# Both directions' value rows as two column tiles ahead of the folds, three fold banks, 8-row constants, first logits in halves

**Profile.** The page is one execution under the profiler, slowest core; times in us unless marked ns, Lnnn a source line. Parts: engine busy times, 40 slices in busy tenths (PEclk is TensorE's granted clock), DMA queues, the critical chain, the costliest instruction groups (busy, mean ns, idle before and its releaser), DMA issues.

```text
span 313.3 us, 6550 instructions
## 1 busy us (share of the span) xinstructions
PE 302.4 (97%) x2618; PEld 276.1 (88%) x2618; DVE 256.1 (82%) x471; ACT 139.2 (44%) x252; POOL 78.3 (25%) x74
## 2 busy tenths in 40 slices
PE   8899899999999999999999999999999999999983
PEld 4787869779999999999999999999999999999971
DVE  6866897797969896989698978988798878884985
ACT  4761551461726262635344353626262617271342
POOL 3019300053034402431161205330443035303000
PEclk9999999999999999999999999999999999999998
DMA  7999035021623170408050805061604341301003
GB/s 221 392 395 383 13 136 183 14 77 66 252 88 115 67 254 34 169 3 314 3 204 3 294 24 201 2 244 74 196 8 176 142 143 61 126 13 67 2 1 134
DMA packets 15553, 41.46 MB, mean 132 GB/s; under 512 B 1922, under 2 KB 2210, under 8 KB 15523
## 3 DMA queue, kind: packets, MB, share of 16 engines
q1 hardware_dynamic: 15522, 41.05, 36.5%
HBM read 32.48 MB, written 8.39 MB: 130 GB/s over the span
## 4 chain that ended last, share of the span: by engine, by line
PE 88%; DVE 5%; DMA 2%; ACT 1%; issue 1%; SPq 1%; DVEq 0%; ACTq 0%
PE lgP L284 41%; PE sP L284 34%; PE trP L377 8%; PE trP L284 5%; DMA xT<-in_xT 2%; PE trP L366 1%; DVE keyblk L965 1%; DVE den L855 1%; ACT xh L560 1%; DVE area_a L765 1%; SPq L215 1%; DVE mx L838 0%; ACT rs_junk L568 0%; DVE sl L759 0%; ACT area_c L583 0%
## 5 line engine op out<-in xcount | busy, mean ns | idle before, releaser
L284 PE MATMUL lgP<-t_hi,sh 128*128 128x304 f32 x256 | 67.5, 333 | 0.3 <-DVE sl L759 0.3
L284 PE MATMUL sP<-xh,w_hi 128*128 128x256 f32 x256 | 62.8, 283 | 0.8 <-ACT xh L560 0.8
L284 PE MATMUL sP<-xh,w_lo 128*128 128x256 f32 x256 | 62.7, 283 | 0.0
L284 PE MATMUL lgP<-t_lo,sh 128*128 128x304 f32 x256 | 59.7, 302 | 0.0
L284 PE MATMUL lgP<-t_hi,sl 128*128 128x304 f32 x256 | 59.5, 301 | 0.0
L575 ACT ACTIVATE sh<-sP 128x512 fp32r<-128x512 f32 x32 | 18.9, 597 | 85.6 <-PE sP L284 83.8
L583 ACT ACTIVATE area_c<-trP 106x512 f32<-106x512 f32 x64 | 36.4, 596 | 39.8 <-PE trP L377 39.8
L284 PEld LDWEIGHTS sP<-xh,w_hi 128*128 128x128 f32 x256 | 49.0, 191 | 1.4 <-ACT xh L560 1.3
L284 PEld LDWEIGHTS sP<-xh,w_lo 128*128 128x128 f32 x256 | 49.0, 192 | 0.1
L284 PEld LDWEIGHTS lgP<-t_hi,sh 128*128 128x128 f32 x256 | 40.8, 189 | 7.9 <-issue 6.6
L284 PEld LDWEIGHTS lgP<-t_lo,sh 128*128 128x128 f32 x256 | 43.0, 188 | 0.0
(11 more groups left out here) (139 smaller groups left out, 448.6 us busy)
## 6 DMA issues: line engine op xcount, KB each, us to landing
out<-area_c SPq DMA_DIRECT2D x32, 256.0 KB, 2.5
adj_sb<-in_adj SPq DMA_DIRECT2D x8, 880.0 KB, 6.4
xT<-in_xT SPq DMA_DIRECT2D x11, 512.0 KB, 4.2
xn<-in_xn SPq DMA_DIRECT2D x8, 512.0 KB, 7.2
area_b<-in_xn SPq DMA_DIRECT2D x8, 512.0 KB, 4.7
area_b<-in_xT SPq DMA_DIRECT2D x5, 512.0 KB, 4.8
area_c<-in_wkT SPq DMA_DIRECT2D x8, 256.0 KB, 7.2
area_b<-in_wq SPq DMA_DIRECT2D x8, 256.0 KB, 8.9
```

What stands on the lines that cost most here:

```text
L284: return nc.tensor.matmul(o, a, b, start=start, stop=stop, skip_group_check=True)
```

**Old kernel.**

| What | Value |
|---|---|
| Median of three runs | 315.22 us (314.45 to 315.71) |
| The profiled execution, its own time | 315.85 us |
| Its span | 313.3 us |
| TensorE matmul busy | 302.4 us (97%) |
| VectorE busy | 256.1 us (82%) |
| ScalarE busy | 139.2 us (44%) |
| GpSimd busy | 78.3 us (25%) |
| Chain that ended last | TensorE 88%, VectorE 5% |
| DMA, mean | 132 GB/s |
| Granted TensorE clock, mean | 0.995 |

**Computes.**

```python
def _gat_attention(self_feat, cond_adj, label_bias, Wq, bq, Wk, bk, Wout, bout):
    kv = self_feat[:, :20]
    qh = (self_feat @ Wq.T + bq).reshape(B, N, H, dh)
    kh = (kv @ Wk.T + bk).reshape(B, ng, H, dh)
    aff = jnp.einsum('bnhd,bmhd->bnhm', qh, kh) * (1.0 / np.sqrt(dh))
    aff = jnp.where(cond_adj[:, :, None, :] > 0, aff, NEG) + label_bias[:, :, None, :]
    w = jax.nn.softmax(aff, axis=-1)
    out_t = jnp.einsum('bnhm,bmf->bnhf', w, kv)
    out = jnp.einsum('bnhf,hgf->bnhg', out_t, Wout) + bout.reshape(H, F // H)
    return out.reshape(B, N, F)

q_exp = jnp.where((v.sum(-1) == 0)[..., None], 0.0, q[:, None, :])
self_feat = jnp.concatenate([v, q_exp], axis=-1) @ W_self.T + b_self
output = self_feat
for d in range(2):
    A = adj_f if d == 0 else jnp.swapaxes(adj_f, 1, 2)
    A = A[:, :, :20, :]
    output = output + _gat_attention(self_feat, A.sum(-1), A @ w_bias + b_bias, Wq[d], bq[d], ...)
return v + jax.nn.relu(output)
```

**Patch.** The value rows of both directions are computed together before the folds, in one PSUM bank: direction 0 in rows 0 to 39, direction 1 in rows 64 to 103. One ScalarE copy of 104 rows takes them out ahead of the fifth fold's. The folds use three banks, since the fourth holds the value rows. The constants are computed in 8 PSUM rows. The first tile's logits run half by half: half 0 after the folds, half 1 around and behind the constants of batch 0. Supergroup 0 has a softmax for each tile instead of one for both. VectorE computes the first six labels of the first edge bias ahead of the keys, and all eleven labels of the second in supergroup 1; the two additions of `crow` move from VectorE to GpSimd. The sync queue loads the adjacency and Wout ahead of Wq, and copies the value rows to `vt` before its wait on the last fold.

```diff
-        foldP = [lgP[:, 1, :], lgP[:, 0, :], trP[:, 1, :], trP[:, 0, :]]
-        valP = [lgP[:, 1, :], trP[:, 0, :]]
+        foldP = [lgP[:, 1, :], trP[:, 0, :], trP[:, 1, :]]
...
+            sp.dma_start(adj_sb[:, :, :, :], adj[0]).then_inc(adj_in, 16)
+            for d in range(ND):
+                sp.dma_start(wo_raw[:, d, :, :], woT[d].rearrange("(c p) n -> p c n", p=P)).then_inc(wo_in[d], 16)
             for c in CHUNKS:
                 for d in range(ND):
                     sp.dma_start(wq_raw[:, d, c, :], wq[d, c * P:(c + 1) * P, :]).then_inc(wq_in[c], 16)
-            sp.dma_start(adj_sb[:, :, :, :], adj[0]).then_inc(adj_in, 16)
-            sp.dma_start(xn_sb[0], xn[0]).then_inc(xn_in[0], 16)
             sp.wait_ge(bout_zeroed, 1)
             sp.dma_start(bout_sb[1:2, :, :], bout).then_inc(bout_in, 16)
-            for d in range(ND):
-                sp.dma_start(wo_raw[:, d, :, :], woT[d].rearrange("(c p) n -> p c n", p=P)).then_inc(wo_in[d], 16)
-            sp.wait_ge(fold_done, NFOLD)
-            sp.dma_start(xn_sb[1], xn[1]).then_inc(xn_in[1], 16)
-            sp.dma_start(xT_sb[2], xT[2]).then_inc(xT_in[2], 16)
-
-            sp.wait_ge(cond_ready, 1)
-            sp.wait_ge(vb_step, L)
-            sp.dma_start(adj_sb[:, :, :, :], adj[1]).then_inc(adj_in, 16)
-            sp.wait_ge(rowsum_ready, 2)
-            sp.dma_start(xn_sb[0], xn[2]).then_inc(xn_in[0], 16)
+            sp.dma_start(xn_sb[0], xn[0]).then_inc(xn_in[0], 16)
...
+            sp.wait_ge(v_ready, 1)
             for d in range(ND):
-                sp.wait_ge(v_ready, d + 1)
                 for r in range(2):
                     for b in range(B):
                         sp.dma_start(vt[r * WB + d * NG:r * WB + (d + 1) * NG, b, :],
-                                     rows_a[b * NG:(b + 1) * NG, d, r * NBLK * DH:(r + 1) * NBLK * DH])\
+                                     rows_a[d * VR + b * NG:d * VR + (b + 1) * NG, 0,
+                                            r * NBLK * DH:(r + 1) * NBLK * DH])\
                             .then_inc(vt_in, 16)
+            sp.wait_ge(fold_done, NFOLD)
+            sp.dma_start(xn_sb[1], xn[1]).then_inc(xn_in[1], 16)
+            sp.dma_start(xT_sb[2], xT[2]).then_inc(xT_in[2], 16)
...
+            def first_logits(h, first, end):
+
+                for c in range(first, end):
+                    if h == 0 and c % 2 == 0:
+                        pe.wait_ge(sl_ready, c // 2 + 1)
+                    for a, m in ((sh, t_hi), (sh, t_lo), (sl, t_hi)):
+                        mm(lgP[:, h, 0:HALFK], a[:, c, 0:P], m[:, 0, c, h * HALFK:(h + 1) * HALFK],
+                           c == 0 and a is sh and m is t_hi, False)
...
-                o = trP[0:VK, e, 0:HALFK]
+                o = trP[0:QW, e, 0:HALFK]
...
-            def value_rows(d):
-
-                pe.wait_ge(wo_in[d], 16)
+            def value_rows():
+
                 for c in range(KC):
-                    last = mm(valP[d][0:N20, :], s20T[:, c, :], wo_raw[:, d, c, :], c == 0, c == KC - 1)
+                    for d in range(ND):
+                        if c == 0:
+                            pe.wait_ge(wo_in[d], 16)
+                        last = mm(lgP[d * VR:d * VR + N20, 0, :], s20T[:, c, :], wo_raw[:, d, c, :], c == 0, c == KC - 1)
...
+            pe.wait_ge(krow_ready, ND)
+            value_rows()
...
-                if n >= 4:
-                    pe.wait_ge(fold_hi, n - 3)
-                    pe.wait_ge(fold_lo, n - 3)
+                if n >= NFB:
+                    pe.wait_ge(fold_hi, n - NFB + 1)
+                    pe.wait_ge(fold_lo, n - NFB + 1)
...
-            pe.wait_ge(fold_hi, NFOLD - 3)
-            pe.wait_ge(fold_lo, NFOLD - 3)
-            value_rows(0)
+            pe.wait_ge(fold_hi, NFOLD // 2)
+            pe.wait_ge(fold_lo, NFOLD // 2)
+            pe.wait_ge(v_ready, 1)
+            first_logits(0, 0, KC)
             pe.wait_ge(fold_hi, NFOLD)
             pe.wait_ge(fold_lo, NFOLD)
             pe.wait_ge(cst2_step, 2)
             pe.wait_ge(bq_ready, 1)
             consts(0, 0)
             consts(0, 1)
-            pe.wait_ge(v_ready, 1)
-
-            for g in range(NSG):
+            first_logits(1, 0, KC // 2)
+            pe.wait_ge(gc_ready, 2)
+            turn_edges(0)
+            first_logits(1, KC // 2, KC)
+            edges(0)
+            consts(1, 0)
+            logits(1, 0, KC)
+            edges(1)
+            consts(1, 1)
+
+            for g in range(1, NSG):
                 logits(2 * g, 0, KC - 1)
-                if g == 0:
...
+                if n == KC:
+                    act.wait_ge(v_done, 1)
+                    act.wait_ge(k_done, 1)
+                    nc.scalar.activation(rows_a[0:VR + N20, 0, :], lgP[0:VR + N20, 0, :], ACT.Copy).then_inc(v_ready, 1)
...
+            edges_out(0)
+            row_sums(1)
+            consts_hi(1, 0)
+            exponentials(1, 0, 1)
+            self_hi(1, 0)
+            self_hi(1, 1)
+            consts_hi(1, 1)
+            exponentials(2, 1, 2)
+            edges_out(1)
...
-            def shift(n, first, end):
-
-                dve.wait_ge(base_set, min(n, NSG))
-                dve.wait_ge(masked, (n - 1) * 2 + 2 if n <= NSG - 1 else NT - 2 + end)
+            def shift(n, first, end, tiles):
+
+                dve.wait_ge(base_set, (tiles + 1) // 2)
+                dve.wait_ge(masked, tiles)
...
+            edge_bias(0, 0, 6)
...
-            edge_bias(0, 0, L)
+            edge_bias(0, 6, L)
             dve.wait_ge(vbn_set, 2)
             edge_rows(0)
             row_flags(0)
-            dve.wait_ge(bout_in, 16)
-            dve.wait_ge(crow_ready, 1)
-            nc.vector.tensor_tensor(crow[:, :], crow[:, :], bout_sb[:, 0, :], ALU.add).then_inc(crow_ready, 1)
-            dve.wait_ge(crow_ready, 2)
-            nc.vector.tensor_tensor(crow[:, :], crow[:, :], bout_sb[:, 1, :], ALU.add).then_inc(crow_ready, 1)
...
+            first_keys(0)
+            mask(0)
+            shift(1, 0, 1, 1)
+            consts_lo(1, 0)
+            zero_flags(0)
+            total(1, 0, 1)
+            weigh(1, 0, 1)
+            mask(1)
+            self_lo(1, 0)
+            self_lo(1, 1)
+            shift(2, 1, 2, 2)
+            row_flags(1)
+            consts_lo(1, 1)
+            total(2, 1, 2)
+            weigh(2, 1, 2)
+
+            for g in range(1, NSG - 1):
                 n = g // 2 + 1
-                more = n < NGR
                 first_keys(g)
                 mask(2 * g)
-                if more:
-                    edge_bias(n, *((0, 6) if g % 2 == 0 else (6, L)))
+                if n < NGR:
+                    edge_bias(n, 6 if g % 2 == 1 and g > 1 else 0, L if g % 2 == 1 else 6)
                     if g % 2 == 1:
                         edge_rows(n)
                         edge_cap(n)
-                if g == 0:
-                    consts_lo(1, 0)
-                if g == NSG - 1:
-                    break
-                if g >= 1:
-                    finish(g - 1)
+                finish(g - 1)
                 mask(2 * g + 1)
-                shift(g + 1, 0, 2)
+                shift(g + 2, 0, 2, 2 * g + 2)
                 row_flags(g + 1)
                 zero_flags(g)
                 self_lo(g + 1, 0)
-                if g == 0:
-                    consts_lo(1, 1)
-                total(g + 1, 0, 2)
+                total(g + 2, 0, 2)
                 self_lo(g + 1, 1)
-                weigh(g + 1, 0, 2)
-
-            shift(NSG, 0, 1)
+                weigh(g + 2, 0, 2)
...
+            pool.wait_ge(bout_in, 16)
+            for d in range(ND):
+                pool.wait_ge(crow_ready, d + 1)
+                nc.gpsimd.tensor_tensor(crow[:, :], crow[:, :], bout_sb[:, d, :], ALU.add).then_inc(crow_ready, 1)
...
```

More of the change, by code:

```diff
@@ L40 @@
 VK = CR + 2 * CN
+QW = 2 * CN
+VR = 64
 NEG = -9000000000000000.0
@@ L139, in build @@
         cst = sb("cst", [P, KC, B, 2])
-        cst2 = sb("cst2", [P, KC, B, VK], F32R)
-        bq_st = sb("bq_st", [P, ND * KC, VK])
+        cst2 = sb("cst2", [P, KC, B, QW], F32R)
+        bq_st = sb("bq_st", [P, ND * KC, QW])
         bk_s = sb("bk_s", [P, ND * KC])
@@ L145, in build @@
         rep_f = sb("rep_f", [P, HK])
+        gc_rows = rep_f[0:QW, :].rearrange("p (e n) -> p e n", e=2)
         keys_sb = sb("keys_sb", [P, ND * KC, B, NG])
         base0 = sb("base0", [P, 2, TPG, ND])
-        rows_a = sb("rows_a", [2 * NV, ND, F])
+        rows_a = sb("rows_a", [P, ND, F])
         crow = sb("crow", [B + 1, F])
@@ L200, in build @@
         WARM = 3
+        NFB = len(foldP)
         CHUNKS = (0, 2, 1, 3)
@@ L226, in _ @@
                     sp.dma_start(wq_raw[:, d, c, :], wq[d, c * P:(c + 1) * P, :]).then_inc(wq_in[c], 16)
-            sp.dma_start(adj_sb[:, :, :, :], adj[0]).then_inc(adj_in, 16)
-            sp.dma_start(xn_sb[0], xn[0]).then_inc(xn_in[0], 16)
             sp.wait_ge(bout_zeroed, 1)
```

(147 more changed lines are left out.)

**Effect.** The edit cost 0.63% of the run time.

The kernel after takes 317.69 us (median; 316.85 to 319.34), beside 315.64 us for the kernel before on the same chips: ratio 1.0063, 95% interval 1.0033 to 1.0093. It is 0.6% slower, and 312.4 us was forecast. The profiled execution took 318.02 us, with a span of 316.2 us (before: 313.3 us) and a mean granted TensorE clock of 0.989 (before: 0.995).

The account below looks back on a forecast made before the run. TensorE was taken as busy from the first logits to the end, so savings at the start count in full unless another engine stops it. Sum: -5.4 + 2.0 - 0.5 + 0.6 + 0.5 = -2.8 us, about 312.4 us, range 309.5 to 314.4 us.

Parts of the forecast that it names:

- All of the second group's edge bias in supergroup 1 leaves VectorE late: 0.5 us: Second group's edge bias, 0.4 us a step, falls after the second supergroup's first mask and makes VectorE late: 0.5 us lost.
- Both directions' value rows in 3.6 us, 1.8 us of it in the hole: Before the folds, value rows as two overlapping column tiles take 3.6 us, 1.8 us in TensorE's idle time: 5.4 us saved.
- Three banks and the value rows' eviction: 2.0 us: Over 16 folds, three banks allow one per 0.62 us against 0.52 us, 1.5 us lost; ScalarE's value-row eviction adds 0.5 us.
- Narrow constants: -0.5 us: Narrow constants help the weighted sum's 32 short matmuls, whose busy time about equals their weight loads: 0.5 us saved.
- Logits halves around the constants: 0.3 us at each of two waits: Logits halves put around the constants leave less work to cover their eviction: 0.3 us lost at each of two waits.
- The strongest way to the other side: Column tiles before the folds don't overlap (another 3.6 us) and VectorE's backlog grows: 317 us; slower by over 0.5%: 0.06.

**Why the prediction was wrong.**

**Main cause.** VectorE's queue in supergroup 1 holds steps of the second group's edge bias (one for each label), then that group's edge rows and cap, and behind them the finish of supergroup 0, the two instructions that empty the PSUM banks which TensorE writes next. The kernel before has five of these steps there, the change all eleven, and TensorE now gets there 2.9 us earlier. It waited 3.51 us for the finish, where the kernel before had no wait, and after the wait its granted clock fell to the 1.2 GHz level for 3.4 us, which made the next input product 1.57 us longer (7.32 us against 5.75 us). These 5.1 us outweigh the 2.9 us. With only VectorE's order altered, so that finish, mask, maximum and subtraction come ahead of the edge rows and cap, the changed kernel took 313.49 us in place of 317.69 us, and the kernel before 315.42 us beside it: ratio 0.994 (95% interval 0.991 to 0.9969).

**"All of the second group's edge bias in supergroup 1 leaves VectorE late: 0.5 us."** This is the step that failed. It named the right place, but the lateness cost 5.1 us in place of 0.5 us, for three reasons:

- The backlog alone was larger. With GpSimd's subtraction of the next input held back, so that it met none of this work, TensorE still waited 1.45 us.
- A collision was no term of the sum. The backlog moved VectorE's cast, the first instruction of the edge rows, from 71.3 us, 2.9 us ahead of a GpSimd subtraction, to 71.97 us, inside one that ran from 71.63 to 74.16 us. The cast took 2.28 us instead of 0.24 us. Holding the subtraction back alone brought the cast back to 0.24 us and the kernel from 317.69 to 315.03 us. The Trainium skill, "SBUF — State Buffer", section "Who interferes with whom", states such a lock between the two engines; by that rule a tensor_scalar can be held as a cast can. The runs agree: when six of the eleven steps were shortened to one column, the cast slipped ahead and the tensor_scalar behind it took 2.41 us instead of 0.24 us, and the kernel stayed at 317.28 us.
- The clock was no term of the sum. It fell after waits of 3.51, 2.83 and 1.45 us, and stayed at its 2.4 GHz level after one of 0.68 us, in the kernel with both the subtraction held back and the short steps (313.58 us). Each of these is read from one profiled execution.

Backlog and collision had to come together for the kernel to be slower than before. With the collision taken away the changed kernel took 315.03 us, and the kernel before 315.63 us beside it. In the kernel before, with GpSimd's subtraction moved to meet VectorE's bias steps, VectorE lost 2.0 us and the kernel took 315.52 us, as without it: 1.29 us of that had been idle time ahead of the finish.

**"Both directions' value rows in 3.6 us, 1.8 us of it in the hole."** Right: 16 records took 3.63 us, where one direction's eight had taken as much, and half of it fills the hole of 1.81 us in which TensorE had waited for the key blocks. The first fold started 4.44 us behind the transposes of the constants instead of 2.41 us, 2.0 us later.

**"Three banks and the value rows' eviction: 2.0 us."** The banks were right, the eviction was not: three folds now took 1.87 us, 0.62 us each, as worked out, and from the first fold to the work behind the last it took 9.87 us against 8.47 us, 1.4 us more. The 0.5 us for the value rows' eviction does not show, as no three folds in a row took over 1.91 us.

**"Narrow constants: -0.5 us."** Wrong: one set of constants took 1.81 us in 8 rows (46.73 to 48.54 us) and 1.85 us in 104 rows (44.76 to 46.61 us). The weight loads of the short matmuls did get shorter (171 to 88 ns each), and eight of these matmuls shrank from 0.87 to 0.69 us, but they start 0.23 us behind the matmul before them instead of 0.14 us, and matmuls on 304 columns keep their spacing.

**"Logits halves around the constants: 0.3 us at each of two waits."** About right in size in this execution, and in part by luck: waits of 0.47, 0.30 and 0.52 us appear between the first constants and the fourth tile, where the kernel before had 0.30 and 0.44 us. Only the one of 0.30 us is a wait for the constants' eviction. It and the one of 0.47 us are absent from three other profiles of kernels that are the same up to there (subtraction held back alone, short steps alone, and the reordered one of 313.49 us).

**The sum.** Up to the last logits of the fourth tile the gain was 2.9 us; the terms without the one for VectorE's lateness had made it -5.4 + 2.0 - 0.5 + 0.6 = -3.3 us. So the start was judged to 0.4 us in this execution (in the three profiles without the two waits the gain up to there was 3.6 to 3.7 us), and the sign went wrong at one term behind it, though the terms ahead of it were partly right by errors that cancel: 0.6 us too much for the banks and eviction, 0.5 us too much gained from the constants. **"The strongest way to the other side"** named the backlog, and made it depend on column tiles that don't overlap. They overlapped; the backlog, the collision that it led to and the clock were enough without that.

**What to carry to other kernels.**

When work moves to another place in an engine's queue, follow that queue to the next thing that a bottleneck engine waits for, and ask whether anything there is urgent and queued behind things that aren't: here two calls (edge rows and cap) moved back behind three others were worth about 4 us (317.69 against 313.49 us). Look too at what the other engine that can block it (GpSimd for VectorE) does at the new time; a shift by some 2 us can bring two instructions together that never met. Price a stall of TensorE with the slower clock that may follow it: here 1.57 us behind a wait of 3.51 us.

**What the runs showed of the hardware.**

- A held VectorE instruction shows as a long instruction and not as idle time: 2.28 us for a cast of 0.24 us, 2.41 us for a tensor_scalar of 0.24 us. Minimum, median and maximum of one line show it at once.
- The first labels' bias, moved ahead of the keys, met GpSimd too: its first instruction, at 27.43 us, took 1.99 us where others on its line take 0.35 us, beside a GpSimd addition of 1.89 us that began in the same moment. VectorE's key blocks, for which the folds wait, began at 33.06 us instead of 30.11 us, and the value rows covered all but 0.28 us of it.
- Instructions with two inputs from SBUF are held as well. In the profiled run with GpSimd held back and the short steps, the first tile's weighting met the GpSimd addition that waits for the adjacency:

```profile
57.22 2.51 DVE L862 TENSOR_TENSOR area_a<-area_a,rden 128x640 f32<-128x640 f32 x1
```

```profile
57.13 1.92 POOL L1070 TENSOR_TENSOR sum<-adj_sb 128x800 int32<-128x800 int32 x1 [17.16 <-DMA adj_sb<-in_adj]
```

  In the kernel after the same weighting took 0.82 us: there it began at 58.46 us, 0.18 us ahead of GpSimd's addition (58.64 us), and it was the addition that took longer, 2.39 us in place of 1.92 us. Here TensorE's wait for the third tile's `sl` was 1.38 us instead of 0.47 us. GpSimd's start there depends on when the adjacency lands, so part of the scatter between executions may come from it, which wasn't tried.
- The length of a wait alone does not tell whether the clock falls: with the subtraction held back, after 1.45 us of waiting at 71 to 73 us, the granted clock was 0.50 in the window from 74 to 76 us, while in the kernel before it stayed at 1.00 after 1.81 us of waiting at 31 us. Why isn't settled by these runs.
- The time at the lower clock differed: about 3.4 us at 0.52 in the kernel after, while with the six short steps it was 0.50 from 74 to 80 us, and the same product took 8.49 us.
